# A decoder layer on one core: the FFN's last 512 tokens laid out by token, with the convolution's taps inside TensorE's weights

## The edit

- Chunk 3 (the last 512 tokens): the tokens go onto the partitions. The three taps are multiplied into copies of the ternary w1 (`tapw`, a high and a low half in f16), so one accumulation of 19 matmuls of 512 columns (`token_product`, eight of them) gives w1, taps and bias at once. SiLU reads the PSUM bank; the token's maximum is then a reduction along the free axis, its scale a column for ScalarE; the rounded rows are transposed by DMA before w2.
- Chunk 2, channel tiles 0 to 3: channels stay on the partitions, with the taps in the weights too (18 matmuls each, `tap_product`). Tiles 4 to 7 keep the old way.
- Chunks 0 to 2: the maximum over channels is one `tensor_reduce` per chunk with absolute values, in place of eight Abs operations of ScalarE and eight maxima of VectorE per pair of chunks.
- The tap weights are made inside the attention loop (ScalarE at n = 9, 11, 13; VectorE at n = 10, 12, 14) from rows that are loaded at n = 8. Chunk 0's SiLU begins there too, at n = 15.
- The last normalisation of the attention takes its inverse root on VectorE, and the hidden steps of n = 16 and 17 come behind it on VectorE.
- GpSimd scales 8, 8 and 5 tiles of chunks 0 to 2 (before 6, 6, 3 and 3 of all four).

```diff
-POOL_TILES = (6, 6, 3, 3)
+POOL_TILES = (8, 8, 5)
+PE_TAPS = 4
 # ScalarE, in the attention loop
+                if n in (9, 11, 13):
+                    tap_high((n - 9) // 2)
...
+                if n >= NT - 1:
+                    silu_rows(0, *((0, 2), (2, 5), (5, CT))[n - NT + 1])
 # VectorE
+            def tap_products(w):
+                eng.wait_ge(S["tap_hi"], w + 1)
+                then(stt(tap_parts[:, 1], tap_rows[:, w], ffs[:, 6:7], tap_parts[:, 0], ALU.mult, ALU.subtract))
+                for h in range(2):
+                    for kk in range(KC):
+                        last = eng.tensor_tensor(tapw[w][h][:, kk], w1q[:, kk], tap_parts[:, h], ALU.mult)
+                last.then_inc(S["tap_w"], 1)
...
+                if 10 <= n < 16 and n % 2 == 0:
+                    tap_products((n - 10) // 2)
...
-            sides(NT + 1)
             x2_last()
             quantise_scales(NCH - 1)
             quantise_rows(NCH - 1)
...
+            def largest_hidden(j):
...
+                eng.tensor_reduce(hmax[:, j * CH:(j + 1) * CH], by_token(j), AX_X, ALU.max, apply_absolute_value=True).then_inc(S["max_out"], 1)
+            def tile_scale(t):
+                i = TPC * 3 + t
+                eng.wait_ge(S["t_silu"], 2 * t + 2)
+                then(eng.tensor_reduce(qsc[:, 0, i:i + 1], h3[:, t % 2], AX_X, ALU.max, apply_absolute_value=True))
+                scales_of(slice(i, i + 1)).then_inc(S["t_scale"], 1)
 # TensorE
+            def tap_product(c):
...
+                dst, cs, m = ps[:, 6 + c % 2], slice(c * P, (c + 1) * P), 0
+                for w, to, of in ((1, slice(0, CH), slice(0, CH)), (0, slice(1, CH), slice(0, CH - 1)), (2, slice(0, CH - 1), slice(1, CH))):
+                    for kk in range(KC):
+                        for hw, hx in HALVES:
+                            last = mm(dst[:, to], tapw[w][hw][:, kk, cs], xqT[:, 2, hx, kk, of], m == 0, m == 17, loose=True)
+                            m += 1
+            def token_product(m):
+                t, half = divmod(m, 2)
+                if m >= 2:
+                    eng.wait_ge(S["t_silu"], m - 1)
+                dst, hs = ps[:, m % 2], slice(half * CH, (half + 1) * CH)
+                mm(dst, row128[0:33], bias_rows[0:33, hs], True, False, loose=True)
...
+                            last = mm(dst[0:n], lhs, tapw[w][hw][:, kk, hs], False, i == 17, loose=True)
+            for c in range(PE_TAPS):
+                tap_product(c)
...
+            third_product(4)
+            third_product(5)
+            eng.wait_ge(S["d_xq"], 16 * NCH)
+            border_product()
...
+            token_product(0)
+            channel_max(0)
+            third_product(6)
+            third_product(7)
+            token_product(1)
+            spread_scales(0)
+            token_product(2)
+            channel_max(1)
+            token_product(3)
+            spread_scales(1)
+            token_product(4)
+            channel_max(2)
+            through_w2(0)
+            token_product(5)
+            spread_scales(2)
+            token_product(6)
+            through_w2(1)
+            token_product(7)
+            through_w2(2)
+            for t in range(TPC):
+                tokens_through_w2(t)
 # ScalarE, the end of its program
+            round_hidden(1)
+            silu_token(6)
+            round_token(2)
+            silu_token(7)
             eng.preload_act_table_set("natural_log_exp_and_others")
             round_hidden(2)
-            round_hidden(3)
+            round_token(3)
+            for j in range(5):
+                rows_out(j)
```

More of the change, by code:

```diff
@@ L298, in hidden, with by_token, borders, token_rows @@
         def hidden(c, j):
-            return h2[:, j // 2, c, (j % 2) * CH:(j % 2 + 1) * CH]
-        def abs_b(c):
-            return habs[:, c] if c < 3 else flat(2 if c % 2 else 6, 2)
+            return h2[:, j, c]
+        def by_token(j):
+            return h2[:, j].rearrange("p c n -> p n c")
+        def borders(j):
+            return h2[:, j, :, 0:CH:CH - 1]
+        def token_rows(i):
+            return [TPC * 3 + t for t in range(2 * i, 2 * i + 2)]
         block = ctx.enter_context(nc.Block())
@@ L382, in _ @@
                     turn_xq(j - 2)
+                if n == 2 * TPC:
+                    eng.wait_ge(S["w_tern"], 4)
+                    eng.wait_ge(S["tail_const"], 2)
+                    for w in range(3):
+                        load(tap_rows[:, w], a["taps"][w].partition_broadcast(P), "d_tp")
+                    for r in (0, 32):
+                        load(bias32[r:r + 1], a["taps"][3].rearrange("(o n) -> o n", o=1), "d_tp")
             turn_xq(NCH - 2)
             turn_xq(NCH - 1)
[L385 to L388, removed]
+            for t in range(TPC):
+                eng.wait_ge(S["t_round"], t + 1)
+                if t == 0:
+                    eng.wait_ge(S["o_ps"], 2)
+                else:
+                    eng.wait_ge(S["d_n"], 16 * t)
+                turn(n3T[:, t], n3[:, t % 2], "d_n")
+            rows = [range(TPC * j, TPC * (j + 1)) for j in range(3)] + [token_rows(i) for i in range(2)]
+            for tiles in rows:
+                eng.wait_ge(S["o_ready"], tiles[-1] + 1)
+                at = slice(tiles[0], tiles[-1] + 1)
+                load(out.rearrange("(t p) c -> p t c", p=P)[:, at], xres[:, at], "d_out")
+            eng.wait_ge(S["d_out"], 16 * len(rows))
         @block.gpsimd
@@ L485, in _ @@
                     ternary(n - TPC - 1)
[L487 to L491, removed]
+            eng.wait_ge(S["p_lo"], NT)
+            eng.memset(minus16, -RND16).then_inc(S["tail_const"], 1)
+            for j in range(3):
                 eng.wait_ge(S["sb_out"], j + 1)
@@ new lines, in bias_low, with silu_rows, silu_last @@
+            def bias_low():
+                eng.wait_ge(S["tap_bias"], 2)
+                eng.activation(bias_rows[32:33], bias32[32:33], ACT.Copy).then_inc(S["tap_bias"], 1)
+            def silu_rows(j, c0, c1):
+                eng.wait_ge(S["hidden_read"], CT * j + c1)
+                h = h2[:, j, c0:c1, 0:CH - 1]
+                eng.activation(h, h, ACT.Silu).then_inc(S["silu_out"], c1 - c0)
+            def silu_last(j):
+                if j == 0:
+                    eng.wait_ge(S["hidden_read"], 2 * CT)
+                else:
+                    eng.wait_ge(S["a_conv"], 1)
+                h = h2[:, j, :, CH - 1]
+                eng.activation(h, h, ACT.Silu).then_inc(S["last_silu"], 1)
@@ new lines, in silu_product, with middle @@
+            def silu_product(c):
+                eng.wait_ge(S["h_ps"], c + 1)
+                if c == 0:
+                    eng.wait_ge(S["pv_ps"], NT)
+                src, y = ps[:, 6 + c % 2], hidden(c, 2)
+                eng.activation(y[:, 0:CH:CH - 1], src[:, 0:CH:CH - 1], ACT.Identity, bias=ffc[:, c, 3:4], scale=1 / UNIT)
+                eng.activation(y[:, 1:CH - 1], src[:, 1:CH - 1], ACT.Silu, bias=ffc[:, c, 3:4], scale=1 / UNIT).then_inc(S["c_silu"], 1)
+            def middle(c):
+                eng.wait_ge(S["h_ps"], c + 1 if c < 6 else c + 2)
+                eng.activation(hidden(c, 2), ps[:, 2 + c % 2], ACT.Identity, bias=ffc[:, c, 3:4],
+                               scale=ffc[:, c, 1:2]).then_inc(S["c_mid"], 1)
@@ new lines, in round_token, with scales_out @@
+            def round_token(t):
+                eng.wait_ge(S["t_scale"], t + 1)
+                if t >= 2:
+                    eng.wait_ge(S["d_n"], 16 * (t - 1))
+                i = TPC * 3 + t
+                eng.activation(n3[:, t % 2], h3[:, t % 2], ACT.Copy, bias=RND16, scale=qsc[:, 1, i:i + 1]).then_inc(S["t_round"], 1)
+            def scales_out(j):
+                eng.wait_ge(S["sb_ps"], j + 1)
+                eng.activation(sbc[:, j * CH:(j + 1) * CH], ps[:, 5], ACT.Copy).then_inc(S["sb_out"], 1)
@@ new lines, in round_hidden, with rows_out @@
+            def round_hidden(j):
+                eng.wait_ge(S["m_dve"], sum(CT - n for n in POOL_TILES[:j + 1]))
+                eng.wait_ge(S["m_pool"], sum(POOL_TILES[:j + 1]))
+                if j == 1:
+                    eng.wait_ge(S["d_xq"], 16 * NCH)
+                if j == 2:
+                    eng.wait_ge(S["o_ps"], 1)
+                eng.activation(n16[j % 2], h2[:, j], ACT.Copy, bias=RND16).then_inc(S["n_ready"], 1)
+            def rows_out(j):
+                w = j % 2
+                seeds(w, TPC if j < 3 else 2, f"o_var{w}", f"o_seed{w}", j // 2)
+                eng.wait_ge(S["o_scale"], j + 1)
+                for t, i in enumerate(range(TPC * j, TPC * (j + 1)) if j < 3 else token_rows(j - 3)):
+                    tile = xres[:, i]
+                    eng.activation(tile, tile, ACT.Identity, bias=lnw[:, w, 2, t:t + 1],
+                                   scale=lnw[:, w, 3, t:t + 1]).then_inc(S["o_ready"], 1)
@@ L752, in scales_out @@
[L752 to L761, removed]
@@ new lines, in _ @@
+                if n == 12:
```

(212 more changed lines are left out.)

193 lines of the change are left out of this document (103 added, 90 removed).

## What the kernel has to compute

```python
def act_quant(x):
    scale = 127.0 / clip(max(abs(x), axis=-1), 1e-05)     # one scale per token
    return clip(round(x * scale), -128, 127) / scale
def weight_quant(w):
    scale = 1.0 / clip(mean(abs(w)), 1e-05)
    return clip(round(w * scale), -1, 1) / scale
h = act_quant(x) @ weight_quant(w1).T     # 256 -> 1024 channels
h = depthwise_conv1d(h, conv_w) + conv_b  # 3 taps per channel, along the tokens, zero padding
h = silu(h)
y = act_quant(h) @ weight_quant(w2).T     # 1024 -> 256; the scale needs the max over 1024 channels
x = layernorm(x + y)
```

## The kernel as it stood

| | us |
|---|---|
| median of 3 runs (lowest to highest) | 567.2 (566.96 to 567.36) |
| the profiled execution, its own time | 567.11 |
| its span | 565.3 |
| PE busy | 436.7 (77%) |
| DVE busy | 441.0 (78%) |
| ACT busy | 327.1 (58%) |
| POOL busy | 264.1 (47%) |

### Profiler output for the unedited kernel

The page is one execution under the profiler, slowest core; times in us unless marked ns, Lnnn a source line. Parts: engine busy times, 40 slices in busy tenths (PEclk is TensorE's granted clock), DMA queues, the critical chain, the costliest instruction groups (busy, mean ns, idle before and its releaser), DMA issues.

```text
span 565.3 us, 6943 instructions
## 1 busy us (share of the span) xinstructions
PE 436.7 (77%) x2365; PEld 260.8 (46%) x2365; DVE 441.0 (78%) x900; ACT 327.1 (58%) x497; POOL 264.1 (47%) x224
## 2 busy tenths in 40 slices
PE   0869989998899889999797996999895805622770
PEld 0655445554465445654364564566453602222660
DVE  4899878988978898998675876765665785997793
ACT  4675764565557556553854356355554444975564
POOL 7201988778677867561423475722222300006610
PEclk9989999999999999999898997999998956965695
DMA  8905000000010000212737525642422402000013
GB/s 240 363 5 186 1 1 0 2 1 0 0 39 0 1 0 2 37 59 91 149 70 124 93 64 99 120 100 61 98 62 61 97 1 37 1 0 0 1 39 111
DMA packets 84200, 34.19 MB, mean 60 GB/s; under 512 B 72640, under 2 KB 81985, under 8 KB 84164
## 3 DMA queue, kind: packets, MB, share of 16 engines
q1 hardware_dynamic: 84164, 33.74, 24.4%
HBM read 13.81 MB, written 2.10 MB: 28 GB/s over the span
## 4 chain that ended last, share of the span: by engine, by line
DVE 35%; PE 28%; ACT 15%; issue 11%; POOL 8%; DMA 2%; ACTq 0%; DVEq 0%; POOLq 0%
PE ps L1301 28%; DVE reg L815 15%; DVE reg L1077 3%; POOL reg L495 3%; ACT reg L699 2%; DVE stats L821 2%; POOL reg L455 2%; POOL reg L396 2%; DMA reg<-reg 2%; ACT reg L523 1%; ACT xres L795 1%; DVE xres L815 1%; ACT xres L615 1%; DVE reg L1223 1%; DVE reg L1245 1%
## 5 line engine op out<-in xcount | busy, mean ns | idle before, releaser
L1301 PE MATMUL ps<-reg 128*128 128x512 f16 (+2 forms) x880 | 199.3, 386 | 17.2 <-ACT reg L650 6.6
L1301 PEld LDWEIGHTS ps<-reg 128*128 128x128 f16 (+2 forms) x880 | 111.7, 129 | 103.3 <-ACT reg L667 9.2
L483 POOL TENSOR_TENSOR reg<-reg 128x1601 f16<-128x1601 f32 x16 | 51.9, 3241 | 110.7 <-ACT reg L705 110.7
L1301 PE MATMUL ps<-vals,reg 128*128 128x257 f16 (+1 forms) x624 | 79.9, 282 | 6.3 <-ACT reg L699 6.1
L1301 PE MATMUL ps<-keysT,reg 128*128 128x512 f16 (+2 forms) x320 | 69.6, 336 | 12.1 <-DVE xres L815 9.1
L699 ACT ACTIVATE reg<-ps,reg 128x512 f32<-128x512 f32 x64 | 32.8, 596 | 67.2 <-DVE reg L812 67.2
L1301 PEld LDWEIGHTS ps<-vals,reg 128*128 128x128 f16 (+1 forms) x624 | 60.6, 100 | 23.8 <-issue 10.5
L815 DVE SCALAR_TENSOR_TENSOR reg<-ps,ffc,reg 128x511 f32<-128x511 f32 (+2 forms) x56 | 45.2, 823 | 29.9 <-ACT reg L601 23.5
L424 POOL TENSOR_SCALAR reg<-reg 128x512 f32<-128x512 f32 x64 | 40.1, 627 | 55.6 <-ACT reg L650 51.3
L815 DVE SCALAR_TENSOR_TENSOR reg<-ps,reg 128x512 f32<-128x512 f32 x64 | 43.3, 678 | 20.2 <-issue 9.4
L1301 PE MATMUL ps<-reg,w1q 128*128 128x512 f16 (+1 forms) x160 | 35.2, 361 | 25.1 <-DMA reg<-reg 20.8
(11 more groups left out here) (165 smaller groups left out, 676.7 us busy)
## 6 DMA issues: line engine op xcount, KB each, us to landing
xres<-in_x SPq DMA_DIRECT2D x4, 512.0 KB, 5.3
out<-xres SPq DMA_DIRECT2D x4, 512.0 KB, 2.9
reg<-in_xw SPq DMA_DIRECT2D x1, 1280.0 KB, 7.5
xres<-in_ctx SPq DMA_DIRECT2D x1, 1152.0 KB
reg<-in_xT SPq DMA_DIRECT2D x2, 514.0 KB, 7.9
reg<-in_xT SPq DMA_DIRECT2D x2, 513.0 KB, 3.9
reg<-in_WkT SPq DMA_DIRECT2D x1, 1024.0 KB, 7.8
reg<-in_WvT SPq DMA_DIRECT2D x1, 1024.0 KB, 9.9
```

What stands on the lines that cost most here:

```text
L483: eng.tensor_tensor(p16[:, b, 1, 0:TK], p32[:, b], p16[:, b, 0, 0:TK], ALU.subtract).then_inc(S["p_lo"], 1)
L1301: return eng.matmul(out_, lhsT, rhs, start=start, stop=stop, skip_group_check=loose)
```

## Expected

TensorE was taken to bound the tail: 68 us from 468 to about 536, plus 5 of waiting and 8 of ending, about 549, 16 saved; less 5 in the attention, net 11 faster: 557 us, range 548 to 569.

## Measured

The kernel now needs 3.1% more time.

The change made the kernel slower: 584.71 us median (584.47 to 586.2, 4 runs) against 567.28 (566.96 to 569.05, 4 runs) of the kernel before in the same rounds. The ratio is 1.0306, 95% interval 1.0279 to 1.0334, which on 567.3 us is 17.4 us. The forecast was 557 us.

The account below looks back on a forecast made before the run.

Parts of the forecast that it names:

- what bound the tail, and what would be spent: Tail after the attention: GpSimd alone holds the chain for 14.8 us; the change spends TensorE's idle time, TensorE becoming the bound.
- The strongest way to slower: Tail: TensorE at half or mixed clock, a third less over 68 us, costs over 20 us, near 577 us; slower 0.16.
- the tail as sums of busy time per engine: From the last transpose near 468 us: TensorE 68 us, to about 536; VectorE some 62 us, just inside that.
- 5 us for waits: Tail: the end of ScalarE's queue (last SiLU, table, rounding before w2 of chunk 2) adds some 5 us of waiting.
- the maximum: VectorE's tail: three maxima of 4096 elements at about 4.9 us, priced as four times 1.218 us.
- the payback in the attention: Attention loop: three tap_products of 3.7 to 6.1 us mostly fit VectorE's free 4.3 us; 5 us charged with loads and ScalarE.
- the head start: Before the tail: two pairs of hidden steps moved behind the last transpose start it about 4 us sooner, ending near 468.
- The rival that fell: Tail, rival in the fewer-matmuls run: TensorE's added work is the bound, time falls 25 us or more, below 560; no chance given.

## Afterwards

### Why the prediction was wrong

The forecast was 557 us, 10 faster; the time was 584.7, ratio 1.0306. The main cause is that the changed tail is a new relay in which TensorE stands behind VectorE's maxima, made longest by their place in VectorE's program, with the making of the tap weights in the attention as a second cause of nearly the same size. With chunk 1's maximum moved ahead of the convolution of tiles 6 and 7, and nothing else, the kernel took 575.6 us (1.0123): 10.4 us of the loss. With VectorE's tap operations left out of the attention (GpSimd filled the weights with ones) it took 577.5 (1.0148): 9.0 us. With the maxima read in the order of memory, eight neighbours at a time, it took 580.1 (1.0181): 7.1 us. With all three it took 561.65 (0.9896), 1% faster than before and 5 us from the forecast.

- **Right: what bound the tail, and what would be spent.** GpSimd's scaling (14.8 us before) left the chain, and TensorE's granted clock was 0.83 on the mean from 480 us on and 1.00 in dense windows. The strongest way to slower that I named, a third less clock over all of TensorE's tail for over 20 us, is not what happened: seven of the eight token products took 4.38 us, and over the whole kernel the group of 512 columns took 0.232 us each against 0.226. The clock did drop where TensorE had waited: 0.57 from 510 to 520 us, where it was busy 1.1 of 10 us, and the token product right behind that wait took 6.89 us. So the low clock followed the waits here, and that product took 2.5 us more.
- **Wrong, the step that failed most: the tail as sums of busy time per engine.** I added TensorE's work from the last transpose on to 68 us, VectorE's to 62, found the second "just inside" the first, and allowed 5 us for waits. TensorE's work was sized well, 66.2 us busy from 480 us on. But in that time it also waits 28 us: 17.3 for two maxima, 8.3 for ScalarE's roundings, 2.6 for others. The two programs fit side by side only if neither waits for the other, but each engine works through its program in order: TensorE's transpose of chunk 0's maxima stands in front of products that were ready, and ScalarE's copy of chunk 0's scales in front of the middle tap of tile 6. For that tap VectorE idled 8.4 us, and only then came its convolution and chunk 1's maximum, for which TensorE idled 10.9 us. This loop of waits is seen by walking the order of the three programs together, not by any sum. My forecast had 81 us from the end of the last transpose to the end of the span (468 to 549). It was 104.5: the transpose's input was ready at 475.6, a transpose of its size takes 4.3, and the span ends at 584.4. The 23 us between them are, to within 1 us, the 28 us of waits less the 5 allowed.
- **Wrong size: the maximum.** I priced 4096 elements at 4.9 us from contiguous operations of 1024. Reading 512 words apart it took 7.1; the same count side by side took 4.4. Two of the three were on the chain.
- **Wrong size: the payback in the attention.** I charged 5 us in all, on the ground that the five VectorE operations that make one tap's weights (`tap_products`) would mostly fit into 4.3 us of VectorE's free time, read from one round. I gave them 3.7 to 6.1 us; they took 6.8. Their own work was inside my range, 4.0 us: 1.28 and four of 0.69. The other 3.0 us came from a wait that I had at nothing: one of the four products each time started beside GpSimd's operation on the exponentials and took 3.71 us, ending 0.54 us after it. And in the kernel before VectorE had been idle for 4.8, 2.2 and 4.9 us in the three rounds in question, not 4.3 each. So these rounds grew by 1.8, 4.5 and 1.8 us, 8.1 in all; with the operations left out, the loop took as long as before. By the same rows, an estimate: 4.0 us of work would have overrun the idle time in the middle round alone, by 2 us. No run moved the products away from GpSimd's operation, so what that is worth is not shown.
- **Wrong size: the head start.** I expected the last transpose 4 us sooner because two pairs of hidden steps moved behind the last normalisation. From the last read of the attention's output to the transpose it was 16.1 us before and 15.0 after. Only one pair (3.9 us with its border operations) had stood in that stretch; against it the inverse root on VectorE added 1.6 us of small operations, and one hidden step of 1.75 us came in ahead of the last operation, in part in a wait for ScalarE, and added 1.3.
- **The rival that fell: too much work for TensorE.** With only a third of the matmuls in the tap and token products, 32.7 us of work less, the kernel still took 579.7 us (1.0208): 5.6 us gained. Of the tap products' 17.4 us, 11.8 were left out there, and next to nothing of it came back, since the work behind them waits for VectorE until 481 us.

What stays open: what the tap weights would cost if VectorE made them clear of GpSimd's operation (not tried), how much of the first wait of 6.4 us would go if TensorE's transpose of chunk 0's maxima stood behind the next token product (not tried), and how the 7.1 us of the contiguous maxima divide, since 5.4 follow from the trace and the interval is 2.6 us wide to each side.

### What to carry to other kernels

When work is moved onto an idle engine, don't compare the engines' sums: write the programs of all engines side by side from the first common event, let every instruction start at the later of its engine and its inputs, and look for an operation that stands behind another which it doesn't need. Here the place of one such operation was worth 10.4 us, while 32.7 us less work on TensorE gave 5.6. Free time between two steps on the chain is a price limit, to be read for each round by itself: 6.8 us of preparation met 4.8, 2.2 and 4.9 us of idle time, and what was over came out at the end. Look also at what the other engines do in that time: 3.0 of the 6.8 us went by beside GpSimd's operation. And an axis swap in the reading pattern of a large reduction has to be priced by a row with that pattern.

### What was unexpected of the hardware

- A VectorE reduction of 4096 f32 elements to 512 took 7.10 us when each group of eight lay 512 words apart, and 4.41 us when they were neighbours.
- A VectorE product of 128x1024 with all operands in f16 took 3.71 us in place of 0.69 when it started while GpSimd combined two 128x1601 operands, and it ended 0.54 us after GpSimd, in 12 of 12 places of four traces. The kernel before shows it too: two VectorE operations of 128x256 that started behind such a GpSimd operation (at 308.99 and 353.96) took 3.01 and 3.10 us, where most of their kind took 0.48. VectorE's convolution steps, which read PSUM, took 0.75 us beside GpSimd as well as alone. A mean hides this: 5.52 us for four reads as 1.38 each.
- Alone, that f16 product took 0.69 us, while the kernel before's maximum of two 128x1024 operands, all in f32, took 1.22. The Trainium skill, VectorE: DVE Perf Modes, The perf-mode tier table, puts `tensor_tensor` on bf16 operands in SBUF at twice the rate of f32. The trace agrees in size, here for f16.
- With 14.9 us less work after 480 us TensorE's mean clock fell from 0.83 to 0.74, and pieces on the chain that stayed ran slower: the 36 products with w2 of the chunks 0 to 2 took 5.8, 5.8 and 6.7 us, in the change 4.1, 4.1 and 5.7.
